# A transformer block on eight cores: the output projection in halves of 64 tokens, and new orders on every engine

## What was changed

The output projection's matmul over 128 tokens becomes two over 64 tokens each, which write partitions 0 to 63 and 64 to 127 of the same columns of the bank. The call lists of TensorE, GpSimd, ScalarE and VectorE are in a new order; they hold the same calls, except that the warm-up transposes near the end are grouped otherwise (three and seven before, twelve after). Of the lists only the ends of TensorE's and ScalarE's are shown.

```diff
                 for j in range(NT - (po in LATE)):
-                    last = nc.tensor.matmul(acc[:, P * j:P * j + P], zT[:, po % 2, P * (NT - 1 - j):P * (NT - j)],
-                                            wo_sb[:, po % NPAIR, :],
-                                            start=(po % NPAIR == 0 and j == 0),
-                                            stop=(po % NPAIR == NPAIR - 1 and j == NT - 1 - (po in LATE)))
+                    for a in range(2):
+                        at = P * (NT - 1 - j) + DH * a
+                        last = nc.tensor.matmul(acc[DH * a:DH * a + DH, P * j:P * j + P], zT[:, po % 2, at:at + DH],
+                                                wo_sb[:, po % NPAIR, :],
+                                                start=(po % NPAIR == 0 and j == 0),
+                                                stop=(po % NPAIR == NPAIR - 1 and j == NT - 1 - (po in LATE)))
                 last.then_inc(o_done, 1)
...
-                nc.tensor.matmul(bank_at["ol", 0][:, 0:P], zT[:, po % 2, 0:P], wo_sb[:, po % NPAIR, :],
-                                 start=(po == LATE[0]), stop=(po == LATE[-1])).then_inc(ol_done, 1)
+                for a in range(2):
+                    last = nc.tensor.matmul(bank_at["ol", 0][DH * a:DH * a + DH, 0:P],
+                                            zT[:, po % 2, DH * a:DH * a + DH], wo_sb[:, po % NPAIR, :],
+                                            start=(po == LATE[0]), stop=(po == LATE[-1]))
+                last.then_inc(ol_done, 1)
...
-            scores(15, 2); scores(15, 1); scores(14, 0); scores(15, 0); values(12); xq_turn(0); oproj(11); oproj(12)
-            gate_up(0, 0); gate_up(0, 1); turn_on_pe(15, 1, 1); values(13); turn_on_pe(14, 0, 1)
-            turn_on_pe(15, 2, 0); turn_on_pe(15, 2, 1); turn_on_pe(15, 1, 0); oproj(13); values(14); values(15)
-            oproj(14); oproj(15); turn_on_pe(14, 0, 0); turn_on_pe(15, 0, 0); xq_turn(1); turn_on_pe(15, 0, 1)
-            values_late(14); values_late(15); oproj_late(14); oproj_late(15); gate_up(1, 0); gate_up(1, 1)
-            warm_end(2); xq_turn(2); warm_end(3); gate_up(2, 0); gate_up(2, 1); hq_turn(0); warm_end(22); xq_turn(3)
-            warm_end(3); gate_up(3, 0); gate_up(3, 1); warm_end(3); hq_turn(1); down(0); down(1); warm_end(7)
-            hq_turn(2); down(2); warm_end(4); hq_turn(3); down(3)
+            scores(15, 1); scores(14, 0); scores(15, 0); xq_turn(0); oproj(11); values(12); gate_up(0, 0)
+            gate_up(0, 1); turn_on_pe(15, 1, 1); values(13); turn_on_pe(15, 1, 0); turn_on_pe(14, 0, 0)
+            turn_on_pe(15, 2, 0); turn_on_pe(15, 2, 1); oproj(12); oproj(13); values(14); values(15); oproj(14)
+            oproj(15); turn_on_pe(14, 0, 1); turn_on_pe(15, 0, 1); turn_on_pe(15, 0, 0); values_late(14)
+            values_late(15); xq_turn(1); oproj_late(14); oproj_late(15); gate_up(1, 0); gate_up(1, 1); warm_end(2)
+            xq_turn(2); warm_end(3); gate_up(2, 0); gate_up(2, 1); hq_turn(0); warm_end(22); xq_turn(3); warm_end(3)
+            gate_up(3, 0); gate_up(3, 1); down(0); hq_turn(1); down(1); warm_end(12); hq_turn(2); down(2)
+            warm_end(4); hq_turn(3); down(3)
...
-            take_turned(15, 2, 0); take_turned(15, 2, 1); take_turned(15, 1, 1); take_turned(15, 1, 0); silu_table()
-            take_z(14); take_z(15); take_turned(14, 0, 0); take_turned(15, 0, 0); take_turned(15, 0, 1); take_xq(1)
-            take_z_late(14); take_z_late(15); silu(1, 0); silu(1, 1); take_xq(2); silu(2, 0); silu(2, 1); take_xq(3)
-            silu(3, 0); silu(3, 1); take_hq(0); take_hq(1); output(0); output(1); take_hq(2); take_hq(3); output(2)
-            output(3)
+            take_turned(15, 2, 1); take_turned(15, 2, 0); take_turned(15, 1, 1); take_turned(14, 0, 0); take_z(14)
+            take_z(15); take_turned(14, 0, 1); take_turned(15, 0, 1); take_turned(15, 0, 0); take_z_late(14)
+            take_z_late(15); take_xq(1); silu_table(); silu(1, 0); silu(1, 1); take_xq(2); silu(2, 0); silu(2, 1)
+            take_hq(0); take_xq(3); silu(3, 0); silu(3, 1); take_hq(1); take_hq(2); output(0); output(1); take_hq(3)
+            output(2); output(3)
```

More of the change, by code:

```diff
@@ L504, in _ @@
[L504 to L513, removed]
@@ L524, in _ @@
-            hq_turn(2); down(2); warm_end(4); hq_turn(3); down(3)
+                for a in range(2):
[3 more added lines that the diff above has]
+                last.then_inc(ol_done, 1)
+            warm(16); x_turn(0); x_turn(1); warm(2); biases(); project(0, 0); project(0, 1); project(1, 1)
@@ new lines, in _ @@
+            project(1, 0); vproj(0); scores(0, 1); scores(0, 2); scores(0, 0); scores(1, 0); project(2, 1)
+            scores(1, 2); scores(1, 1); vproj(1); vproj(2); project(2, 0); vproj(3); vproj(4); vproj(5); x_turn(2)
+            vproj(6); project(3, 1); project(3, 0); scores(2, 1); vproj(7); scores(2, 0); scores(2, 2); scores(3, 2)
+            project(4, 1); scores(3, 1); scores(3, 0); vproj(8); project(5, 1); project(4, 0); project(5, 0)
+            values(0); scores(4, 0); scores(4, 2); scores(4, 1); scores(5, 0); project(6, 1); oproj(0); values(1)
@@ new lines, in _ @@
+            vproj(9); project(6, 0); vproj(10); scores(5, 1); scores(5, 2); scores(6, 2); oproj(1); values(2)
+            scores(6, 0); scores(6, 1); vproj(11); project(7, 0); project(7, 1); project(8, 0); project(8, 1)
+            oproj(2); values(3); scores(7, 1); scores(7, 0); scores(7, 2); vproj(12); vproj(13); oproj(3); values(4)
+            scores(8, 0); scores(8, 2); scores(8, 1); project(9, 0); project(10, 0); project(9, 1); values(5)
+            scores(9, 2); scores(9, 0); scores(9, 1); project(10, 1); project(11, 1); project(11, 0); scores(10, 1)
@@ new lines, in _ @@
+            scores(10, 0); scores(10, 2); oproj(4); values(6); oproj(5); values(7); scores(11, 0); scores(11, 1)
+            project(12, 1); oproj(6); oproj(7); project(12, 0); vproj(14); vproj(15); scores(11, 2); scores(12, 2)
+            scores(12, 1); scores(12, 0); values(8); project(13, 1); project(14, 1); project(13, 0); values(9)
+            scores(13, 1); scores(13, 2); scores(13, 0); project(14, 0); project(15, 1); project(15, 0); oproj(8)
+            values(10); scores(14, 1); scores(14, 2); oproj(9); oproj(10); values(11); ffn_weights(); scores(15, 2)
@@ L644, in wf9 @@
                 nc.gpsimd.tensor_tensor(blocks(wf_in[:, :]), blocks(wy), over_block(wsc, P, WBLK), ALU.mult).then_inc(wf_set, 1)
[L646 to L664, removed]
@@ L665, in _ @@
-            xq_set(3); hq_set(1); hq_unit(2)
+            x_root(0); x_root(1); x_root(2); normalise(0, 1); normalise(0, 0); normalise(1, 0); res_bias(0)
+            res_bias(1); move(0, 2); move(0, 0); move(0, 5); move(0, 1); move(0, 3); move(0, 4); normalise(1, 1)
+            normalise(2, 1); move(1, 4); normalise(2, 0); move(1, 2); move(1, 0); move(1, 1); move(1, 3); move(1, 5)
+            move(2, 5); move(2, 1); normalise(3, 0); move(2, 3); move(2, 0); move(2, 2); normalise(3, 1); move(2, 4)
@@ new lines, in _ @@
+            wf4(); normalise(4, 0); move(3, 4); move(3, 2); move(3, 1); move(3, 5); normalise(4, 1); move(3, 0)
+            move(3, 3); normalise(5, 0); move(4, 0); normalise(5, 1); move(4, 5); move(4, 1); move(4, 2); move(4, 4)
+            move(4, 3); move(5, 1); move(5, 0); move(5, 5); move(5, 2); move(5, 3); normalise(6, 0); normalise(6, 1)
+            move(5, 4); normalise(7, 1); move(6, 4); move(6, 0); move(6, 2); normalise(7, 0); move(6, 1); wf9()
+            move(6, 5); move(6, 3); move(7, 3); move(7, 0); normalise(8, 1); move(7, 4); move(7, 1); move(7, 2)
@@ new lines, in _ @@
+            move(7, 5); normalise(8, 0); normalise(9, 0); normalise(9, 1); move(8, 1); move(8, 4); move(8, 0)
+            move(8, 5); move(8, 2); move(8, 3); move(9, 3); normalise(10, 1); move(9, 5); move(9, 4); move(9, 2)
+            move(9, 1); normalise(10, 0); move(9, 0); normalise(11, 0); f_root(0); f_root(1); move(10, 2)
+            normalise(11, 1); move(10, 0); move(10, 3); move(10, 4); move(10, 5); move(10, 1); normalise(12, 0)
+            move(11, 1); move(11, 0); move(11, 2); normalise(12, 1); move(11, 3); move(11, 4); move(11, 5)
@@ new lines, in _ @@
+            normalise(13, 0); move(12, 1); normalise(13, 1); xq_unit(0); move(12, 5); move(12, 2); move(12, 3)
+            move(12, 4); move(13, 1); move(12, 0); normalise(14, 1); move(13, 0); move(13, 5); move(13, 2)
+            move(13, 3); move(13, 4); normalise(15, 1); move(14, 0); move(14, 1); normalise(14, 0); xq_unit(1)
+            move(14, 3); move(14, 4); move(14, 2); move(14, 5); normalise(15, 0); xq_set(1); hq_unit(0); hq_sign(0)
+            hq_set(0); f_root(2); xq_sign(2); xq_unit(2); xq_set(2); f_root(3); xq_sign(3); xq_unit(3); xq_set(3)
@@ L667, in _ @@
+            hq_set(1); hq_unit(2)
         @block.scalar
@@ L838, in take_weights @@
                 last.then_inc(wt_taken, 1)
[L840 to L844, removed]
```

(112 more changed lines are left out.)

28 lines of the change are left out of this document (1 added, 27 removed).

## The computation

```python
x = x + attn(layernorm(x))     # q, k, v, causal softmax(q k / 8) v, then the line below
out = jnp.einsum('bqhk,hkd->bqd', z, O) + Ob
x = x + ffn(layernorm(x))      # silu(fp4(x) fp4(wg)) * (fp4(x) fp4(wu)), fp4 of it times fp4(wd)
```

## The kernel as it stood

| what | value |
|---|---|
| time, two runs | 180.27 and 199.94 us |
| the profiled execution's own time | 179.5 us |
| its span on the slowest core | 177.8 us |
| TensorE matmul (PE) busy | 168.0 us, 94% |
| VectorE (DVE) busy | 151.9 us, 85% |
| ScalarE (ACT) busy | 142.5 us, 80% |
| GpSimd (POOL) busy | 122.6 us, 69% |
| granted TensorE clock, cores | 0.987 to 1.000 |

### One profiled run, no edit

One profiled execution on the slowest core, in us unless ns is written; L12 is line 12 of the kernel. 1 busy time (PEld: TensorE's weight loads), 2 busy tenths in 40 slices (PEclk: granted clock), 3 DMA queues, 4 the chain that ended last, 5 costly groups with the idle time before them and its releaser, 6 DMA issues.

```text
span 177.8 us, 4311 instructions; the slowest of 8 cores (175.0 to 177.8 us)
## 1 busy us (share of the span) xinstructions
PE 168.0 (94%) x1100; PEld 115.4 (65%) x1100; DVE 151.9 (85%) x494; ACT 142.5 (80%) x407; POOL 122.6 (69%) x220
## 2 busy tenths in 40 slices
PE   4899999999999999999999999999999999999883
PEld 4576655566666856657658655675475896677762
DVE  0874999999899989999999899799999638998930
ACT  1468999999999999999999999989987953213430
POOL 3301186998999999798989979799999863416000
PEclk9999999999999999999999999999999999999999
DMA  5868200866746677566737767577665100000012
GB/s 124 190 141 200 77 6 18 212 156 188 189 129 183 179 200 202 147 178 181 219 80 199 187 169 230 150 194 200 194 188 144 33 6 0 0 0 0 11 52 59
DMA packets 21031, 23.18 MB, mean 130 GB/s; under 512 B 10392, under 2 KB 15088, under 8 KB 21008
## 3 DMA queue, kind: packets, MB, share of 16 engines
q1 hardware_dynamic: 15232, 14.82, 30.7%
q0 software_dynamic: 2880, 7.18, 15.3%
q10 hardware_dynamic: 2896, 0.92, 2.2%
HBM read 3.24 MB, written 0.52 MB: 21 GB/s over the span
## 4 chain that ended last, share of the span: by engine, by line
PE 61%; DVE 13%; issue 7%; POOL 6%; SPq 4%; ACT 4%; DMA 3%; DVEq 0%; POOLq 0%; ACTq 0%
PE bank L336 15%; PE bank L370 13%; PE bank L487 6%; PE bank L291 5%; DVE sc L906 5%; PE bank L292 4%; PE bank L293 4%; SPq L224 4%; PE bank L473 3%; POOL sc L600 3%; DVE squares L929 3%; PE bank L440 2%; PE bank L312 2%; DMA x_in<-ttn_normalized_resid_pre 2%; PE bank L376 1%
## 5 line engine op out<-in xcount | busy, mean ns | idle before, releaser
L681 ACT ACTIVATE sc<-sc,negmax 128x384 f32<-128x384 f32 (+3 forms) x128 | 70.5, 564 | 1.1 <-DVE negmax L906 1.1
L600 POOL TENSOR_SCALAR sc<-sc,rinv 128x384 f32<-128x384 f32 (+1 forms) x96 | 53.5, 570 | 12.4 <-DVE rinv L916 11.6
L906 DVE CUSTOM_DVE_ANT_0 sc<-bank,mask 128x384 f32<-128x384 f32 (+3 forms) x128 | 55.7, 478 | 0.5 <-PE bank L336 0.3
L336 PE MATMUL bank<-k_sb,q_sb 64*128 64x256 f32 (+3 forms) x256 | 40.8, 449 | 0.4 <-ACT q_sb L703 0.4
L370 PE MATMUL bank<-pT,v 128*64 128x384 f32 (+2 forms) x248 | 35.2, 406 | 0.3 <-issue 0.2
L336 PEld LDWEIGHTS bank<-k_sb,q_sb 64*128 64x128 f32 x256 | 21.7, 186 | 14.2 <-issue 8.4
L681 ACT ACTIVATION_READ_ACCUMULATOR sc<-sc,negmax 128x1 f32 x128 | 26.0, 203 | 0.0
L224 POOL DMA_DIRECT2D pT<-squares x48 | 24.8, 519 | 1.5 <-DVE squares L929 1.3
L929 DVE STREAM_TRANSPOSE squares<-sc 128x1024 f32<-128x1024 f32 (+1 forms) x23 | 23.9, 1049 | 1.9 <-DMA pT<-squares 1.0
L370 PEld LDWEIGHTS bank<-pT,v 128*64 128x64 f32 x248 | 16.1, 136 | 13.0 <-issue 9.2
L929 DVE STREAM_TRANSPOSE w_in<-sc 128x1024 f32<-128x1024 f32 (+1 forms) x21 | 21.4, 1047 | 0.9 <-issue 0.4
(11 more groups left out here) (133 smaller groups left out, 289.3 us busy)
## 6 DMA issues: line engine op xcount, KB each, us to landing
pT<-squares SPq DMA_DIRECT2D x70, 80.0 KB, 2.6
pT<-w_in SPq DMA_DIRECT2D x70, 80.0 KB, 2.4
pT<-squares POOLq DMA_DIRECT2D x42, 80.0 KB, 2.6
pT<-w_in POOLq DMA_DIRECT2D x42, 80.0 KB, 2.6
wo_sb<-in_L_attn_O SPq DMA_DIRECT2D x1, 512.0 KB, 5.6
out_x<-y_out SPq DMA_DIRECT2D x4, 128.0 KB, 1.9
pT<-squares SPq DMA_DIRECT2D x10, 48.0 KB, 2.0
pT<-squares POOLq DMA_DIRECT2D x6, 48.0 KB, 2.0
```

What stands on the lines that cost most here:

```text
L336: last = nc.tensor.matmul(to[a][:, at:at + m], q_sb[rows, hs % 2, P * i:P * i + P], k_sb[rows, hs % 2, 0:m], start=True, stop=True)
L600: last = nc.gpsimd.tensor_scalar(p, p, rinv[:, h % 2, a, i:i + 1], 1.0, ALU.mult, ALU.mult)
L681: last = nc.scalar.activation(p, p, ACT.Exp, scale=-1.0, bias=negmax[:, he % 2, a, i:i + 1], accum_out=rsum[:, he % 2, a, i:i + 1])
L906: last = nc.vector.tensor_tensor_reduce(out=sc[:, h % 2, a, AT[i]:AT[i] + m], in0=bank_at[f"S{c}{a}", h][:, at:at + m], in1=mask[:, SEQ - ...
```

## Timing with the edit

Change in run time: +1.8%.

The change makes the kernel slower: 183.13 us, the median of 11 runs, and the ratio of its time to that of the kernel before is 1.0179, with a 95% interval of 1.0144 to 1.0214. That is 3.2 us (0.0179 x 179.9, the median that the kernel before had in the later comparisons). Executions of either kernel near 200 us had one die at a lower granted clock (0.84), and the ratio leaves them out.

What follows compares the result with a forecast made beforehand. TensorE was taken to bound the kernel over its long middle. Terms of 0.6, 0.5 and 1.0 us summed to 2.1 us off the profiled execution's 179.5 to 180.3 us: 178.0 us predicted, range 175.3 to 181.0 us.

Steps and rivals of the forecast that it cites:

- three terms: Output projection in halves 0.6 us, earlier residual 0.5 us, shorter queue at the end 1.0 us: 2.1 us off in sum.
- 62 times the difference: Output projection on TensorE: a pair of halves costs 0.22 us for 0.23 whole; over 62 matmuls 0.6 us less.
- A new order was held to move nothing: Between 60 and 80 us TensorE is always busy, so only less TensorE time counts; reordering other engines gains nothing.
- The strongest counter-case: A buffer freed later by ScalarE idles TensorE 0.2 us in each of 16 pairs: 3 us more, ending at 181.5 us.
- The residual: After TensorE's last output projection: ScalarE's table load moved behind it and its neighbours rearranged take 0.5 us off.
- The end: Last transposes: with the first down projection before the second turn, the queue is shorter there, about 1.0 us less.

## Review

### Why the prediction was wrong

The prediction was 178.0 us, 2.1 us less than before, made of three terms; the kernel takes 183.13 us, 1.8% more. All three terms were too good, and what sets the outcome was in none of them.

**The main cause.** In the stretch from the first multiplication with v to the residual of the second sequence (mean of eight cores) the changed kernel needs 108.49 us and the kernel before 105.58 us. Of these 2.91 us, 2.07 us are idle time of TensorE and 0.84 us are busy time. It idles 3.00 us in all, 2.2 us of it in front of multiplications with v, where the landing of a DMA ended the two longest waits. With half of the DMAs that move the turned probabilities left out in both kernels, 1.7 of the 2.91 us are gone. Each part of the change alone made the kernel 0.97% slower, but in another way: the halves in the old lists added 2.02 us of TensorE's busy time and the new lists with the projection whole 1.16 us, with 0.65 us less and 0.21 us more idle time. Only the two together wait like this.

**The halves change the shape of the array.** The prediction took a whole matmul at 0.23 us and two halves at 0.22 us, and 62 times the difference as 0.6 us gained. That step failed. The pace within a call is as it was read, even a little closer (224 ns whole, 218 ns in halves, so 0.4 us at most). But a rate taken inside a long run of equal matmuls leaves out the way in and out. With the halves between two input projections, the next call starts 1.35 us after the last projection's start instead of 1.05 us; over the stretch the halves alone added 2.0 us of TensorE time, without idle time. That it is the place and not the number of instructions was shown by a pair of kernels in which eleven projections were moved beside the multiplications with v, which use the array in the same halves: there the halves made the stretch 0.23 us shorter than the whole projection did, not 1.37 us longer. The Trainium skill, in TensorEngine Tiling (Array Packing), section Key Properties, says that changing the tiling mode, and not just the tile, drains TensorE. By that rule the trace agrees: the first matmul in the new shape starts 0.32 us after an input projection's last one, where it was 0.24 us in the old shape. In the changed kernel's own lists, this part is nearly gone: 41 changes of shape in the stretch against 39, and against the same lists with the projection whole the halves save 0.32 us of busy time.

**A new order was held to move nothing,** since TensorE was busy in 20.00 of 20.00 us. This step failed in two ways. Busy time itself depends on the order: with the projection whole, the new lists hold five more changes of shape and cost 1.16 us more busy time. And an engine that is busy throughout can be made to wait. The strongest counter-case named was idle time of 0.2 us a pair, 3 us and 181.5 us in all (178.0 and 16 times 0.2 would be 181.2), through buffers that ScalarE frees late. The size was near (idle time in the stretch rose from 0.93 to 3.00 us), the cause was another: TensorE waits at a few multiplications with v, 1.36 us at pair 11 and 0.99 us at pair 14, for DMAs that lay the turned probabilities in place. With half of those DMAs left out in both kernels, the idle time fell to 0.51 us and the distance between the kernels in the stretch from 2.9 to 1.2 us. This path had little room already. SyncE issues ten moves for each pair, one every 0.61 us at best, which took it 6.1 to 7.5 us on the slowest core, and a pair takes 7.2 us in the kernel before (101.1 us from the first to the fifteenth multiplication with v, over 14). The traces of before had shown it: a transpose on VectorE waited 1.0 us for a landing, and between 97.9 and 132.0 us SyncE's queue stood still for no more than 0.3 us at a time. With the projection in halves and the new order in the second sequence alone there are 2.0 us of idle time, with the new order in the first alone 0.4 us.

**The residual** was to come 0.5 us earlier than the two gains already counted. It comes 3.8 us later on the slowest cores (2.8 us in the mean of eight), and VectorE idles 2.18 us in front of it instead of 2.01: it waits for TensorE as it did, and TensorE is late.

**The end** was to give 1.0 us and gives 0.23 us (30.14 us from the start of the residual to that of the last copy of the output, 30.37 before). The step that failed is that the queue in front of the last transposes would be shorter. The moved down projection never stood there: a down projection and four warm-up transposes stand in front of them in both kernels, and they start 3.50 us after the transposes of the step before (175.20 - 171.70, and 171.65 - 168.15). The chain of before:

```profile
167.38 0.77 PE bank L312 x7
168.15 0.45 PE bank L451 x4
...
171.65 0.45 PE bank L451 x4
```

The moved down projection did leave the queue one step earlier, but there the changed kernel has twelve warm-up transposes where seven stood (1.31 against 0.77 us), and the gain is 0.23 us. The last transposes still start 0.8 us after VectorE's last step is over (175.20 against 173.50 + 0.89). That the warm-ups are what holds them was not tried.

**What stays open.** With half of the DMAs left out, the changed kernel still needs 1.2 us more in the stretch, 0.5 us idle behind VectorE's score evictions and 0.7 us busy. Of the busy time two more changes of shape explain a part: by the distances between starts, a change costs about 0.1 us at the border and 0.05 to 0.1 us in the first matmuls of the new shape (0.82 instead of 0.77 us from the first record to the last of a projection in halves, 0.88 instead of 0.78 us of a whole one), so 0.3 to 0.4 us for two and 0.8 to 1.0 us for the five of the new lists alone (an estimate from these distances). And why the halves bring 1.9 us more idle time than the whole projection in the new lists, though they save busy time, is not known. At pair 11 of the changed kernel the last moves of SyncE and of GpSimd were issued 0.08 us apart and took 4.4 and 4.1 us to land; with the projection whole they were 0.9 us apart and took 2.5 and 2.8 us (medians of eight cores). The Trainium skill, in DMA: Bandwidth & Descriptors, section Issuing engines are not separate DMA queues, says that DMAs of all issuing engines run on the same 16 DMA engines and interleave. That would fit, but no run separates the two issues, and on one core of the kernel before they were 0.05 us apart and took 2.9 and 2.6 us, so it is not shown.

### What to carry to other kernels

Price a change of the array's shape at its borders, not by the pace inside: look up which shape the neighbouring calls have, and count how many changes of shape the new list holds against the old one. A TensorE that is busy throughout can still lose by a new order, at the borders between shapes and by the slack that the order takes from others; read, before the change, how long before each call its operand had landed, for the transfers above all. And undo each half of a combined change by itself, and compare busy and idle time as well as the total: here two losses of 1% added up to 1.8%, but each half alone lost busy time, and together they lost mostly by waits.

### What the runs showed of the hardware that was not expected

A change from the whole array to its column halves took about 0.1 us at the entry (0.32 us to the next start instead of 0.24 us), and going there and back about 0.3 us, with TensorE shown as busy. Where a neighbouring call had changed the shape anyway, as scores do, the halves cost 0.11 us.

In the first 15 us the cores of one execution differ by 3.3 us though they run the same program: the first score matmul starts between 12.0 and 15.3 us in the kernel before. On its core 7 the matmuls of the input projection follow each other every 0.43 us until 13.7 us, the pace of the lower clock level, 1.2 GHz (512 columns in 0.43 us), and every 0.23 us after that, that of 2.4 GHz; on core 6 they run at 0.23 us from 8.7 us on. The granted clock is given as 1.00 for both cores between 9 and 13.5 us, so it was read from the pace; on core 1, which has the slow pace until 12 us, it is given as 0.62. Spans of single cores can therefore not be compared over a microsecond or two; stretches behind it can.

Moves landed 1.9 to 5.0 us after their issue in the changed kernel and 1.9 to 4.2 us before, with nearly the same median (2.6 and 2.5 us). One of the longest, 5.05 us, is the one that the multiplication with v of pair 11 waited for.
